# Between attention and the expert tiles: weight requests, row transposes and tile list in another order

### What does this kernel compute?

```python
q, new_k, new_v = (layernorm(x) @ W.T + b for W, b in ((Wq, bq), (Wk, bk), (Wv, bv)))   # x: 8 x 512 x 256
k, v = concat(ctx, new_k), concat(ctx, new_v)                                # ctx: 8 x 1024 x 256
x = x + softmax(q @ k.T / 8) @ v
h = layernorm(x)                                                             # 4096 tokens
e = argmax(h @ centroids.T)                                                  # one of 8 experts per token
y = h + relu((layernorm(h) * g[e] + b[e]) @ w1[e].T + b1[e]) @ w2[e].T + b2[e]
a = sigmoid(h @ centroids[e])
out = x + a * y + (1 - a) * h
```

### What was edited?

SyncE asks for the first half of tile 1's `w2` before it stores the last batch's rows, for the second half of its `w1` between the two stores, and for the second half of `w2` only once the first gather of tile 1 has landed; the two buffers of that `w2` are swapped. ScalarE and VectorE wait for the first half of these weights alone where they use only it, and ScalarE splits the first half of `w1` earlier. TensorE turns the rows of tile 1 between the two halves of tile 0's second matmul. VectorE makes the low parts of tile 1's `w1` ahead of the tile list, and the operands of tile 1 (`expert_x(1, 1)`) in the middle of it, instead of all three behind it.

```diff
--- before.py
+++ after.py
@@ -217,7 +217,7 @@
             return [buf[:, n * FC // 2:(n + 1) * FC // 2] for n in range(2)]
 
         w1_raw = [[k_raw[:, n] for n in range(DC)], [x1[n][:].rearrange("p t d -> p (t d)") for n in range(DC)]]
-        w2_raw = [in_parts(v_raw), [h_sb[:], probs[:, 0:FC // 2 * D].rearrange("p (c d) -> p c d", d=D)]]
+        w2_raw = [in_parts(v_raw), [probs[:, 0:FC // 2 * D].rearrange("p (c d) -> p c d", d=D), h_sb[:]]]
         w1_hi, w1_lo = k_hi, k_lo
         w2_hl = [in_parts(v_hl[0]), [v[:] for v in vn_hl]]
         w2_hi, w2_lo = [[[part[:, :, n] for part in parts] for parts in w2_hl] for n in range(2)]
@@ -445,15 +445,15 @@
             batches(sp, body)
 
             last_rows = rows[LAST * S:].rearrange("(p t) w -> p t w", p=P)
+            sp.wait_ge(p_turned, KB * QT * B)
+            second_w2(0)
             sp.wait_ge(row_ok, B + 1)
             sp.dma_start(last_rows[:, :, REST:], row_sb[:, :, REST:]).then_inc(rows_out, 16)
+            sp.wait_ge(w1_in[1], 16)
+            second_w1(1)
             sp.wait_ge(norm_ok, QT * B)
             sp.wait_ge(gate_ok, B)
             sp.dma_start(last_rows[:, :, 0:REST], row_sb[:, :, 0:REST]).then_inc(rows_out, 16)
-            second_w1(1)
-            sp.wait_ge(p_turned, KB * QT * B)
-            second_w2(0)
-            second_w2(1)
 
             def load_w(j, par):
 
@@ -487,6 +487,9 @@
 
             sp.wait_ge(aff_ps, B + 1)
             load_vec(1, 1)
+            sp.wait_ge(gathered[1][0], 16)
+            sp.wait_ge(w2_in[1], 16)
+            second_w2(1)
             sp.wait_ge(meta_ok, 2)
             sp.wait_ge(ctx_hi_ok, NPIECE * (B + 1))
             sp.wait_ge(ctx_lo_ok, NPIECE * (B + 1))
@@ -794,7 +797,7 @@
                     act.activation(xe_hi[0], xe, ACT.Copy).then_inc(xe_hi_ok, 1)
 
             def w1_part(j, par, n):
-                act.wait_ge(w1_in[par], w_value(j, par))
+                act.wait_ge(w1_in[par], 16 if isinstance(j, int) and j == 1 and n == 0 else w_value(j, par))
                 if isinstance(j, int) and j == 1:
                     act.wait_ge(scored, KB * QT * B)
                 elif n == 0:
@@ -802,7 +805,7 @@
                 act.activation(w1_hi[par][:, n], w1_raw[par][n], ACT.Copy).then_inc(w1_hi_ok, 1)
 
             def w2_part(j, par, n):
-                act.wait_ge(w2_in[par], w_value(j, par))
+                act.wait_ge(w2_in[par], 16 if isinstance(j, int) and j == 1 and n == 0 else w_value(j, par))
                 if isinstance(j, int) and j == 1:
                     act.wait_ge(resid_ok, HALVES)
                     act.wait_ge(pv_done, QT * B)
@@ -882,6 +885,7 @@
             ln(1, LAST + 1, last_tile)
             turned_h_last(2)
             hidden(0, 0, 0)
+            w1_part(1, 1, 0)
             ln(2, LAST)
             act.wait_ge(last_step.sem, last_step.per + 2)
             act.activation(ea[:], top[:, :, 0], ACT.Exp, scale=-1.0).then_inc(gate_exp, 1)
@@ -890,7 +894,6 @@
             for n in range(1, FC // 2):
                 hidden(0, 0, n)
                 hidden_hi(0, n)
-            w1_part(1, 1, 0)
             w1_part(1, 1, 1)
             expert_x(1, 1)
             w2_part(1, 1, 0)
@@ -1385,6 +1388,8 @@
 
             for n in range(FC // 2):
                 hidden_lo(0, n)
+            w1_rest(1, 1, 0)
+            w1_rest(1, 1, 1)
             residual(0, 0, 0)
             residual(0, 0, 1)
             link(dve.tensor_tensor(over[:], cnt[:, :, None].broadcast_to([P, E, MAXT]), thr[:], ALU.is_gt))
@@ -1398,6 +1403,7 @@
             step[0] += 1
             link(dve.scalar_tensor_tensor(out=step_col[:, 0:E - 1], in0=tl1[:, 0:E - 1], scalar=-float(HALVES),
                                           in1=used_step[:, 0:E - 1], op0=ALU.mult, op1=ALU.add))
+            expert_x(1, 1)
             link(dve.tensor_tensor(past[:, rest], tile_j[:, rest], ends[:, None, 0:E - 1].broadcast_to([P, n, E - 1]),
                                    ALU.is_gt))
             link(dve.tensor_tensor(past_t[:, rest], past[:, rest],
@@ -1409,9 +1415,6 @@
             link(dve.tensor_scalar(meta_f[:, 1, rest], meta_f[:, 1, rest], col_0[:, 0:1], float(E * RANKS - HALVES),
                                    ALU.add, ALU.min))
             dve.tensor_copy(meta[:, :, rest], meta_f[:, :, rest]).then_inc(meta_ok, 1)
-            w1_rest(1, 1, 0)
-            w1_rest(1, 1, 1)
-            expert_x(1, 1)
             store_tile(0, 0, 0)
 
             def tile_body(j, par):
@@ -1644,8 +1647,8 @@
                     if f % 2:
                         ins.then_inc(mm1_ok, 1)
 
-            def second_matmul(j, par):
-                for k in range(HALVES):
+            def second_matmul(j, par, halves=range(HALVES)):
+                for k in halves:
                     ks = slice(k * P, (k + 1) * P)
                     if some(HALVES * (j - 1) + k + 1):
                         pe.wait_ge(o_ok, HALVES * (j - 1) + k + 1)
@@ -1738,8 +1741,9 @@
             pe.matmul(ps_cnt_last, ones[:], acc[:], start=False, stop=True).then_inc(cnt_ps, 1)
             first_matmul(0, 0, range(6, 8))
             fill_table(LAST)
-            second_matmul(0, 0)
+            second_matmul(0, 0, range(1))
             turn_rows(1, 1)
+            second_matmul(0, 0, range(1, HALVES))
 
             def tile_body(j, par):
                 first_matmul(j, par, range(FC))
```

### Where does the old version spend its time?

How to read it: one execution, slowest core, us unless ns; L and a number is a source line. 1 busy time by engine, 2 the same in 40 slices (tenths; PEclk the granted TensorE clock), 3 DMA queues, 4 the chain that set the end, 5 groups by cost and what they waited for, 6 DMA issues and landing times. The chain is left out here.

```text
span 727.9 us, 15156 instructions
## 1 busy us (share of the span) xinstructions
PE 701.9 (96%) x4474; PEld 619.8 (85%) x4474; DVE 616.0 (85%) x1529; ACT 448.9 (62%) x782; POOL 264.1 (36%) x230
## 2 busy tenths in 40 slices
PE   8999999999999999999999977999999999999993
PEld 6888888888888888888878876889899999999993
DVE  5776987986997988888888789799999999999992
ACT  4554436435445555446445636888888889898971
POOL 2321312313222323322224234345455545554541
PEclk9999999999999999999999998999999999999998
DMA  5311112303104104104024117777777877685700
GB/s 195 145 59 47 41 59 81 111 13 132 72 0 145 58 0 145 59 1 146 1 72 166 47 45 238 280 239 217 245 233 238 255 232 253 224 280 180 247 13 0
DMA packets 33993, 94.91 MB, mean 130 GB/s; under 512 B 8987, under 2 KB 14365, under 8 KB 31904
## 3 DMA queue, kind: packets, MB, share of 16 engines
q1 hardware_dynamic: 28064, 81.76, 33.5%
q0 software_dynamic: 5888, 12.67, 5.4%
HBM read 85.44 MB, written 14.48 MB: 137 GB/s over the span
## 5 line engine op out<-in xcount | busy, mean ns | idle before, releaser
L1462 PE MATMUL ps_pv<-v_hl,pt_hi 128*128 128x512 f32 x256 | 93.6, 399 | 2.7 <-DVE pt_lo L1039 2.7
L725 ACT ACTIVATE probs<-ps_s,neg_max 128x1536 f32<-128x1536 f32 x32 | 49.4, 1545 | 65.1 <-DVE neg_max L1034 65.1
L542 POOL TENSOR_TENSOR v_hl<-v_raw,v_hl 128x1024 fp32r<-128x1024 f32 x18 | 43.2, 2400 | 125.0 <-ACT v_hl L695 125.0
L592 POOL DMA_INDIRECT row_sb<-rows,tok x44 | 48.8, 1109 | 98.7 <-DVE xn L1353 52.4
L1454 PE MATMUL ps_s<-xt_hi,k_hi 128*128 128x256 f32 x276 | 79.1, 287 | 2.6 <-DVE xt_lo L1222 2.6
L1455 PE MATMUL ps_s<-xt_lo,k_hi 128*128 128x256 f32 x276 | 78.7, 285 | 0.0
L1456 PE MATMUL ps_s<-xt_hi,k_lo 128*128 128x256 f32 x276 | 78.6, 285 | 0.0
L821 ACT ACTIVATE x_both<-ps_s,vec 128x256 f32<-128x256 f32 x138 | 57.5, 468 | 31.4 <-PE ps_s L1456 31.4
L733 ACT ACTIVATE pt_hi<-ps_a 128x512 fp32r<-128x512 f32 x63 | 37.5, 596 | 57.8 <-PE ps_a L1542 57.4
L625 POOL DMA_INDIRECT out<-vn_f,tok_out x46 | 59.2, 1286 | 38.4 <-DVE vn_f L1366 22.3
L1384 DVE TENSOR_TENSOR v_hl<-x_both,v_hl 128x512 fp32r<-128x512 f32 x92 | 63.3, 689 | 10.9 <-ACT v_hl L832 10.9
(11 more groups left out here) (288 smaller groups left out, 2194.5 us busy)
## 6 DMA issues: line engine op xcount, KB each, us to landing
x<-in_keys_src SPq DMA_DIRECT2D x22, 512.0 KB, 5.3
k_raw<-in_keys_src SPq DMA_DIRECT2D x22, 512.0 KB, 5.0
v_raw<-in_vals_src SPq DMA_DIRECT2D x22, 512.0 KB, 7.2
k_raw<-in_keys_src SPq DMA_DIRECT2D x9, 1024.0 KB, 4.9
v_raw<-in_vals_src SPq DMA_DIRECT2D x9, 1024.0 KB, 4.9
rows<-row_sb SPq DMA_DIRECT2D x7, 1032.0 KB, 4.4
h_sb<-in_vals_src SPq DMA_DIRECT2D x11, 512.0 KB
probs<-in_vals_src SPq DMA_DIRECT2D x11, 512.0 KB
```

What stands on the lines that cost most here:

```text
L542: pool.tensor_tensor(*args, ALU.subtract).then_inc(ctx_lo_ok, 1)
L725: act.activation(probs[:], ps_s[:].rearrange("p a n -> p (a n)"), ACT.Exp, bias=neg_max[:, 0:1], scale=SCALE, accum_out=sums[:, par, t:t + ...
L1462: return pe.matmul(bank[:], ahi, b_hl.rearrange("p n d -> p (n d)"), start=first, stop=last)
```

### How fast was the old version?

| what | value |
|---|---|
| time, median of 3 | 730.11 us (729.72 to 731.32) |
| profiled execution | 729.61 us, span in the profile 727.9 us |
| TensorE (PE) busy | 701.9 us, 96% of the span |
| VectorE (DVE) busy | 616.0 us, 85% |
| ScalarE (ACT) busy | 448.9 us, 62% |
| GpSimd (POOL) busy | 264.1 us, 36% |

### What was predicted before the run?

TensorE, without slack from about 460 us, was taken as the bound: tile 1's second matmul starts 3.4 us later, of which 3.1 us was taken for a faster gather, giving 733.2 us (range 730.5 to 735.2).

### What happened to the run time?

Change in run time: +0.89%.

The changed kernel takes 736.71 us (median of four, 735.55 to 737.76) against 729.91 us (median of four, 729.55 to 731.32): a ratio of 1.0089, with a 95% interval of 1.0075 to 1.0103. Slower was forecast, but by less than half as much (3.1 us).

What follows compares the result with a forecast made beforehand.

Steps and rivals of the forecast that it cites:

- What bounds the kernel: From about 460 us on TensorE has no slack; the change is worth what it moves tile 1's second matmul.
- the tile list comes too late: VectorE's new order puts list, gather and weights of tile 2 about 3.4 us later, so tile 1's second matmul too.
- How late the list is: VectorE, busy without a gap, makes low parts (2.35 us) and tile 1's operands (about 1.1 us) before the list is done.
- The gain in front: TensorE's 2.58 us wait for tile 1's operands goes; tile 1's first matmul, begun at 451.21, could begin near 449.4.
- The gather of tile 2: Landing 9.2 us behind its second issue, rows at about 463.3; perhaps a little faster, so 3.1 us of the 3.4.
- TensorE's wait: Before turning tile 2's gathered rows, ahead of tile 1's second matmul: some 7 to 8 us instead of 1.19.
- The later weights of tile 2: They hold ScalarE up before the hidden layer of tile 1, which would cost about 1 us by itself.

### Why the forecast of slower was right and its size was not

**What bounds the kernel: right.** The forecast held that TensorE has no slack behind the passage from attention to the expert tiles, so that the change is worth what it moves the second matmul of tile 1. In the profiles, from the first matmul of tile 2 to the end of the span it is 261.7 us before and 262.3 us after the change.

**The main cause: the tile list comes too late, for the order on VectorE.** The gather of tile 2's rows hangs on the list, TensorE's turn of these rows on the gather, and the second matmul of tile 1 stands behind that turn. This was forecast, and the runs show it. With VectorE's old order put back alone, the changed kernel is level with the kernel before (ratio 0.9999); with the new order alone in the kernel before, the whole loss is there (1.0089). The new order of the weights and the turn of the rows between the halves, both still in the first of these kernels, neither cost nor gain beyond 0.2% there (interval 0.9981 to 1.0017). In six kernels (the two and four with VectorE's order or the turn put one way or the other) the rows of tile 2 are turned 11.6 to 12.9 us behind the end of the list, wherever that lies: 459.89 behind 447.22 before, 465.73 behind 453.69 after.

**How late the list is: mis-sized, the first reason for the miss.** The forecast summed 2.35 us of low parts and 1.1 us of operands to 3.4 us, and took VectorE to be busy without a gap. But the operands are now in the middle of the list, and they hang on a chain of other engines: gather of tile 1, turn on TensorE, scaling on ScalarE. So VectorE stood still inside the list, 1.68 us in the changed kernel and 2.23 us with the rows turned behind both halves. The list is 6.47 us later, 4.98 without the 1.49 us that this profiled execution lost at 422 us, where TensorE ran at the lower clock for a while (I count that as chance). With the operands alone moved behind the list, the loss was half (1.0044 against 1.0089): the operands and their wait cost about as much as the low parts.

**The gain in front: it did not come.** The forecast had the first matmul of tile 1 begin at 449.4 us; it began at 453.71 (452.22 without the chance part), against 451.21 before. Its hope was that the rows of tile 1 would be there when the first half of tile 0's second matmul ended. They were not. The last matmul of that half starts at 446.45, the turn at 448.90, after an idle time of 2.05 us. With the weights out of the way the two gathers of tile 1 do land sooner, 3.8 us behind their issue against 4.9 us before (medians), but GpSimd issues them from 443.42 to 446.33, too late for that. From the turn on (448.90 to 453.71) the granted clock was 0.65, and the second half took 4.43 us (449.28 to 453.71) instead of 2.83. That a gain there goes into the wait for the rows of tile 2 was forecast rightly: with VectorE's old order put back, the work in front ended 0.83 us earlier than before the change, and that wait was 2.02 us instead of 1.19.

**The gather of tile 2: faster by more than was allowed for, and not for the reason given.** It landed 7.8 us behind its second issue (457.92 to 465.73), not 9.2; the forecast took off 0.3 us and put that down to the weight requests moved to an idle time. But with the new weight requests and VectorE's old order it took 9.28 us, and with VectorE's new order alone 7.41. What is faster behind the second issue was in good part slower in front of it: the first of the two gathers kept GpSimd 2.04 us and not 1.12, and counted from the first issue the rows take 10.16 us against 10.63 (before, where that issue is at 449.26). From the list to the turn 0.63 us is won (12.67 to 12.04). So the turn is 5.84 us later, 4.35 without the chance part.

**TensorE's wait: 6.12 us, and not the 7 to 8 forecast.** That figure didn't follow from the forecast's own terms, which give 6.4 us: the old wait of 1.19, the 3.4 by which the rows are later, and the 1.8 by which the first matmul of tile 1 was to begin earlier. As it came out, the rows were later by more and that matmul ended later too (at 459.61 and not 458.70).

**The later weights of tile 2: no cost seen.** The forecast had them hold ScalarE up ahead of the hidden layer of tile 1. They do: ScalarE waits 7.84 us for them and begins that layer at 461.28 instead of 454.37. But TensorE waits longer for the rows, and the profile shows no idle time of it in the second matmul (466.50 to 473.73).

**The lower clock behind the wait: left out, the second reason for the miss.** The forecast counted the wait and not the clock after it. From the turn of tile 2's rows to the first matmul of tile 2, this is the work before and after (granted clock third from the end; 1.00 is the higher level, 2.4 GHz, and 0.74 a mean of both levels, 2.4 and 1.2 GHz):

```profile
459.89:466.17 6.28, 6.28 (x37) 5.39 (x37) 4.91 (x11) 5.24 (x7) 1.32 (x2) 1.00 0.68 271
```

```profile
465.73:473.73 8.00, 8.00 (x36) 7.02 (x37) 5.71 (x12) 6.07 (x9) 2.49 (x3) 0.74 0.62 243
```

The same work takes 1.72 us more. That the clock goes with the idle time is borne out by a run in which 92 small matmuls filled the wait: the work then took 6.07 us at a clock of 1.00. With 64 of them, 2.70 us of idle time were left, and the clock was 0.78 over the same work. In all four profiles with a wait of 4.39 to 6.12 us the four transposes right behind it took 1.11 us, and in the four with 2.70 us or less 0.63 to 0.65. The times don't settle the clock's share: the runs with 92 and with 64 have nearly the same ratio (1.0056 and 1.0054). The Trainium skill, in its page "TensorE: Matmul & The Clock Gate", section "What's actually happening", has that "the default state is throttled, and activity releases the throttle". The trace agrees: 0.74 behind the wait and 1.00 where it was filled.

**The sum.** List 4.98 us later, less 0.63 that the path from list to turn became shorter (12.67 to 12.04 us), makes 4.35; with 1.72 for the clock it is 6.07 us. With the chance part (1.49) and 0.54 in the rest of the span (262.27 and not 261.73) this is the whole of the 8.1 us between the two profiles. The medians are 6.80 us apart; the 0.7 us between that and 6.07 lies within the spread of single executions (735.55 to 737.76), and how many of these have the chance part is not known. The forecast was 3.1.

### What carries over to other kernels?

Before work is put into the middle of a serial chain, ask what that work itself waits for: a chain on one engine that a later stage's transfers hang on should hold nothing that hangs on another engine. Where two waits follow each other on the bottleneck, shortening the first is worth nothing while the second ends at a fixed time. And price a longer wait of TensorE with the lower clock behind it: here, by the rows, 1.7 us on top of 4.4.

### What did the runs show of the hardware that I had not expected?

The lower clock behind a wait is not a matter of its length alone. At 422 us TensorE waited 2.6 to 2.7 us in the profiles of all eight kernels (before, after and the six variants); five went on at a clock of 1.00 and three at 0.74 over 421.5 to 428 us, which put all that follows about 1.5 us later. One of the three differs from the kernel before only in VectorE's order behind 440 us, so a difference of that size between two profiles can be the execution's and not the kernel's.
